# Work moved between VectorE, GpSimd and ScalarE in a group-attention kernel, and transfers in another order

**Trace summary.** One profiled execution on the slowest core, in us unless ns is written; L12 is line 12 of the kernel. 1 busy time (PEld: TensorE's weight loads), 2 busy tenths in 40 slices (PEclk: granted clock), 3 DMA queues, 4 the chain that ended last, 5 costly groups with the idle time before them and its releaser, 6 DMA issues.

```text
span 3624.9 us, 139123 instructions
## 1 busy us (share of the span) xinstructions
PE 3379.0 (93%) x52244; PEld 1632.9 (45%) x52244; DVE 3486.9 (96%) x2253; ACT 2961.5 (82%) x6274; POOL 1856.2 (51%) x779
## 2 busy tenths in 40 slices
PE   2999999999999999999999999999999999999997
PEld 1444444444444444444444444444444444444443
DVE  8899999999999999999999999999999999999995
ACT  2788888888888888888878888888888888888886
POOL 2455554545555455555545555545555555555553
PEclk9999999999999999999999999999999999999998
DMA  5366666666666666666666666666666766666655
GB/s 141 90 157 154 149 158 153 159 151 158 153 160 152 154 159 150 160 150 157 153 154 150 162 151 152 157 151 159 151 158 151 159 151 155 153 150 158 161 133 102
DMA packets 1115266, 547.03 MB, mean 151 GB/s; under 512 B 65712, under 2 KB 1114544, under 8 KB 1114544
## 3 DMA queue, kind: packets, MB, share of 16 engines
q1 hardware_dynamic: 1114544, 537.33, 64.2%
HBM read 268.63 MB, written 268.44 MB: 148 GB/s over the span
## 4 chain that ended last, share of the span: by engine, by line
SPq 62%; issue 20%; PE 8%; DVE 4%; POOL 3%; ACT 2%; DMA 1%; POOLq 0%; ACTq 0%; DVEq 0%
SPq L237 32%; SPq L229 30%; PE conv_ps L689 5%; PE pos_ps L689 2%; POOL gated L277 2%; DVE sp_buf L545 1%; DVE fold L563 1%; ACT sp_buf L333 1%; POOL rstd L266 1%; DVE sums L574 1%; DVE sp_buf L555 1%; DMA out<-sp_buf 1%; ACT junk L397 0%; DVE mx L587 0%; DVE fold L567 0%
## 5 line engine op out<-in xcount | busy, mean ns | idle before, releaser
L689 PE MATMUL conv_ps<-gated,W_conv 64*32 64x512 f32 x49152 | 2849.2, 595 | 76.4 <-ACT sp_buf L333 42.0
L689 PEld LDWEIGHTS conv_ps<-gated,W_conv 64*32 64x32 f32 x49152 | 1168.7, 106 | 1571.1 <-issue 1501.3
L277 POOL TENSOR_TENSOR gated<-gate_w,gate_hr 128x2048 f32<-128x2048 f32 x256 | 919.5, 3614 | 994.8 <-DVE gate_hr L629 986.8
L333 ACT ACTIVATE sp_buf<-conv_ps,weights 128x512 f32<-128x512 f32 x1024 | 690.1, 675 | 411.2 <-DMA out<-sp_buf 220.6
L266 POOL TENSOR_TENSOR rstd<-var_e,consts 128x1 f32<-128x1 f32 x256 | 348.6, 1362 | 686.2 <-ACT var_e L370 686.2
L545 DVE SCALAR_TENSOR_TENSOR sp_buf<-xt,negm,sp_buf 128x2048 f32<-128x2048 f32 x256 | 600.2, 2345 | 57.8 <-ACT sp_buf L387 57.2
L555 DVE SCALAR_TENSOR_TENSOR sp_buf<-sp_buf,kfac,xt 128x2048 f32<-128x2048 f32 x256 | 602.1, 2352 | 9.0
L637 DVE SCALAR_TENSOR_TENSOR gated<-xt,negm,gated 128x2048 f32<-128x2048 f32 x256 | 596.2, 2369 | 7.4 <-POOL gated L277 7.4
L574 DVE TENSOR_REDUCE sums<-xt 128x16 f32<-128x2048 f32 x256 | 583.4, 2280 | 0.0
L587 DVE TENSOR_REDUCE mx<-xt 128x2 f32<-128x4096 f32 x128 | 564.4, 4409 | 0.0
L356 ACT ACTIVATE junk<-sp_buf,negm 128x2048 bf16<-128x2048 f32 x256 | 512.9, 2003 | 39.9 <-ACT share L349 39.0
(11 more groups left out here) (80 smaller groups left out, 1752.2 us busy)
## 6 DMA issues: line engine op xcount, KB each, us to landing
xt<-in_x SPq DMA_DIRECT2D x2048, 128.0 KB, 2.8
out<-sp_buf SPq DMA_DIRECT2D x2048, 128.0 KB, 2.5
weights<-in_by_channel SPq DMA_DIRECT2D x1, 116.5 KB, 2.1
S_chan<-in_same_channel SPq DMA_DIRECT2D x1, 64.0 KB, 1.9
masks<-in_row_masks SPq DMA_DIRECT2D x1, 12.0 KB, 2.0
```

The costliest lines, as they stand in the source:

```text
L277: nc.gpsimd.tensor_tensor(gated[:, d, j, 1:1 + NB, 1:1 + W], gate_w[:, d, j].unsqueeze(1).to_broadcast([P, NB, W]), gate_hr[:, d, j].unsqu ...
L333: nc.scalar.activation(sp_buf[:, g, k * BB:(k + 1) * BB], conv_ps[:, k], ACT.Identity, bias=V["b_s3"], accum_out=sums2).then_inc(evac, 1)
L689: return nc.tensor.matmul(ps, lhsT, rhs, start=start, stop=stop)
```

**Starting point.**

| | before |
|---|---|
| time, median of 3 | 3622.36 us |
| the profiled execution's own time, and its span | 3626.78 us, 3624.9 us |
| busy: TensorE, VectorE, ScalarE, GpSimd | 3379.0, 3486.9, 2961.5, 1856.2 us |
| chain that ended last, by engine | SPq (SyncE's queue of transfers) 62%, issue 20%, PE 8%, DVE 4%, POOL 3%, ACT 2% |
| SyncE in the timeline from 1506.45 us | 16 stores issued in 13.16 us, from 1519.82 us 16 loads issued in 12.55 us |
| granted TensorE clock, mean | 0.982 |
| DMA busy in 1500 to 2000 us | 0.67 of 16 engines, 154 GB/s |
| VectorE waits for ScalarE's sigmoid (L387), 1500 to 2000 us | 6.1 us, 11 times |
| VectorE waits for the column gate (L412), 1500 to 2000 us | 3.1 us, twice |

**Task.**

```python
# x: (8, 512, 128, 128) float32, cut into 256 groups of 16 channels
gx = group_norm(x)                                  # (x - m) * rstd for each group
gap, gmp = mean(gx, (2, 3)), max(gx, (2, 3))
channel_weight = sigmoid(_gn(conv1x1([gap, gmp], w_cc, b_cc)))
hw = conv1x1([mean(gx, 3), mean(gx, 2)], w_s1, b_s1)
pos_h, pos_w = sigmoid(conv1x1(hw_h, w_ph, b_ph)), sigmoid(conv1x1(hw_w, w_pw, b_pw))
sx = conv3x3(gx * pos_h * pos_w, w_s3) + b_s3       # 16 -> 16 channels
spatial_weight = sigmoid(_gn(sx, gn2_w, gn2_b))
out = x + gx * (channel_weight * spatial_weight)
```

**Modification.** The two row sums of a unit (one for each group) become one operation over both groups, which waits for the loads of both. The row gate times rstd is made by GpSimd ahead of its gate products, not by VectorE, and `end_factor` (k) stands between the two gate products. In ScalarE's list the position gates of the next unit stand ahead of the evacuation of the last bank. The eight transfers of a group go out in the order 0, 4, 1, 5, 2, 6, 3, 7. The second group of a unit is finished in another form: ScalarE makes 1 + k s over the gate in place, VectorE multiplies it by (x - m), and then subtracts -m, an operation with one tensor input, where it had multiplied by k and added x.

```diff
...
@@ -158,6 +159,9 @@
         def row_partitions(r):
             at = QUAD * (r // 2) + r % 2
             return slice(at, QUAD * (r // 2 + 1), 2)
+
+
+        ROW_ORDER = [r + half for r in range(RB // 2) for half in (0, RB // 2)]
 
         def later(n, first):
 
@@ -225,7 +229,7 @@
                         come = group(x_g, 2 * v + j)
                         if later(v, XS):
                             sp.wait_ge(final, 2 * (v - XS) + j + 1)
-                        for r in range(RB):
+                        for r in ROW_ORDER:
                             sp.dma_start(xt[row_partitions(r), vs, j], come[r]).then_inc(x_in[vs][j], 16)
 
                 def store(u, s, j):
@@ -266,12 +271,20 @@
                 nc.gpsimd.tensor_tensor(rstd2[:, g:g + 1], var2_e[:, g:g + 1], consts[:, 0:1],
                                         ALU.pow).then_inc(rstd2_done, 1)
 
+            def scaled_row_gate(u, s):
+
+                pool.wait_ge(gates_done, 4 * u + 4)
+                if later(u, 2):
+                    pool.wait_ge(gp_done, 2 * (u - 1))
+                nc.gpsimd.tensor_tensor(gate_hr[:, s % 2], gate_h[:, s % 2],
+                                        rstd[:, s, 0:2].unsqueeze(2).to_broadcast([P, 2, NB]),
+                                        ALU.mult).then_inc(ghr_done, 1)
+
             def gate_products(u, s, j):
 
                 d = s % 2
                 if j == 0:
                     pool.wait_ge(ghr_done, u + 1)
-                    pool.wait_ge(gates_done, 4 * u + 4)
                 if later(u, 2):
                     pool.wait_ge(conv_mm, 8 * (u - 2) + 4 * (j + 1))
                 nc.gpsimd.tensor_tensor(gated[:, d, j, 1:1 + NB, 1:1 + W],
@@ -303,12 +316,14 @@
                 b, sb_ = t - 1, (q - 1) % XS
                 c, sc = t + 2, (q + 2) % XS
                 if real(a):
+                    scaled_row_gate(a, sa)
                     gate_products(a, sa, 0)
+                if real(t):
+                    end_factor(t, q)
+                if real(a):
                     gate_products(a, sa, 1)
                 if real(b):
                     rstd2_power(b, sb_, 0)
-                if real(t):
-                    end_factor(t, q)
                 if real(b):
                     rstd2_power(b, sb_, 1)
                 if real(c) or real(a):
@@ -386,6 +401,14 @@
                 flat = sp_buf[:, g].rearrange("p b w -> p (b w)")
                 nc.scalar.activation(flat, flat, ACT.Sigmoid, scale=scale2[:, g:g + 1],
                                      bias=bias2[:, g:g + 1]).then_inc(sig2, 1)
+
+            def gate_plus_one(u, s):
+
+                flat = sp_buf[:, 2 * (s % 2) + 1].rearrange("p b w -> p (b w)")
+                act.wait_ge(sig2, 2 * u + 2)
+                act.wait_ge(kfac_done, u + 1)
+                nc.scalar.activation(flat, flat, ACT.Identity, scale=kfac[:, s, 1:2],
+                                     bias=consts[:, 8:9]).then_inc(one_plus, 1)
 
             def square1(u, s, j, come):
 
@@ -448,10 +471,10 @@
                 a, sa = t + 1, (q + 1) % XS
                 b, sb_ = t - 1, (q - 1) % XS
                 c, sc = t + 2, (q + 2) % XS
+                if real(a):
+                    gates(a, sa)
                 if real(b):
                     evacuate(b, sb_, 7)
-                if real(a):
-                    gates(a, sa)
                 if real(t):
                     channel_gate(t, q)
                 if real(c):
@@ -482,6 +505,7 @@
                     square2(t, q, 0)
                 if real(b):
                     spatial_gate(b, sb_, 1)
+                    gate_plus_one(b, sb_)
                 if real(t):
                     evacuate(t, q, 6)
 
@@ -542,6 +566,8 @@
                 n = 2 * u + j
                 flat = sp_buf[:, g].rearrange("p b w -> p (b w)")
                 dve.wait_ge(sig2, n + 1)
+                if j == 1:
+                    dve.wait_ge(one_plus, u + 1)
                 nc.vector.scalar_tensor_tensor(flat, xt[:, s, j].rearrange("p b w -> p (b w)"), negm[:, s, j:j + 1],
                                                flat, ALU.add, ALU.mult).then_inc(fin_a, 1)
 
@@ -556,6 +582,13 @@
                                                xt[:, s, j].rearrange("p b w -> p (b w)"),
                                                ALU.mult, ALU.add).then_inc(final, 1)
 
+            def add_mean(u, s, j):
+
+                g = 2 * (s % 2) + j
+                flat = sp_buf[:, g].rearrange("p b w -> p (b w)")
+                dve.wait_ge(fin_a, 2 * u + j + 1)
+                nc.vector.tensor_scalar(flat, flat, negm[:, s, j:j + 1], None, ALU.subtract).then_inc(final, 1)
+
             def fold_columns(u, s):
 
                 if later(u, 1):
@@ -566,16 +599,19 @@
                     dve.wait_ge(pos_mm, u)
                 nc.vector.tensor_tensor(fold4[:], fold8[:, :, 0:4], fold8[:, :, 4:8], ALU.add).then_inc(fold4_done, 1)
 
-            def row_sums(u, s, j, come):
-
-                dve.wait_ge(x_in[s][j], come)
+            def row_sums(u, s, come):
+
+                for j in range(2):
+                    dve.wait_ge(x_in[s][j], come)
                 if later(u, 2):
                     dve.wait_ge(pos_mm, u - 1)
-                nc.vector.tensor_reduce(sums[:, s % 2, j], xt[:, s, j], AX_X, ALU.add).then_inc(sums_done, 1)
+                nc.vector.tensor_reduce(sums[:, s % 2].rearrange("p j b -> p (j b)"),
+                                        xt[:, s].rearrange("p j b w -> p (j b) w"), AX_X,
+                                        ALU.add).then_inc(sums_done, 1)
 
             def totals(u, s):
 
-                dve.wait_ge(sums_done, 2 * u + 2)
+                dve.wait_ge(sums_done, u + 1)
                 if later(u, XS):
                     dve.wait_ge(ch_mm, u - XS + 1)
                 nc.vector.tensor_reduce(all_in[:, s, 2:4], sums[:, s % 2], AX_X, ALU.add).then_inc(tot_done, 1)
@@ -620,16 +656,6 @@
                     dve.wait_ge(final, 2 * (u - XS) + 2)
                 nc.vector.tensor_scalar(negm[:, s], norm_ps[:, 2:4], -1.0, None, ALU.mult).then_inc(negm_done, 1)
 
-            def scaled_row_gate(u, s):
-
-                dve.wait_ge(gates_done, 4 * u + 4)
-                dve.wait_ge(rstd_done, u + 1)
-                if later(u, 2):
-                    dve.wait_ge(gp_done, 2 * (u - 1))
-                nc.vector.tensor_tensor(gate_hr[:, s % 2], gate_h[:, s % 2],
-                                        rstd[:, s, 0:2].unsqueeze(2).to_broadcast([P, 2, NB]),
-                                        ALU.mult).then_inc(ghr_done, 1)
-
             def modulate(u, s, j):
 
                 dve.wait_ge(gp_done, 2 * u + j + 1)
@@ -643,11 +669,7 @@
                 c, sc = t + 2, (q + 2) % XS
                 e, se = t + 3, (q + 3) % XS
                 if real(e):
-                    row_sums(e, se, 0, loads(k, q, 3))
-                if real(a):
-                    scaled_row_gate(a, sa)
-                if real(e):
-                    row_sums(e, se, 1, loads(k, q, 3))
+                    row_sums(e, se, loads(k, q, 3))
                     totals(e, se)
                 if real(c):
                     channel_maxima(c, sc)
@@ -666,7 +688,7 @@
                     fold_columns(e, se)
                 if real(b):
                     gate_x(b, sb_, 1)
-                    add_x(b, sb_, 1)
+                    add_mean(b, sb_, 1)
 
             turns(dve, body)
 
@@ -735,7 +757,7 @@
 
                 def positions():
                     if real(c):
-                        pe.wait_ge(sums_done, 2 * c + 2)
+                        pe.wait_ge(sums_done, c + 1)
                         pe.wait_ge(fold4_done, c + 1)
                         pe.wait_ge(negm_done, c + 1)
                         if later(c, 1):
```

More of the change, by code:

```diff
@@ L97, in conv_attention @@
         kfac = sb("kfac", [P, XS, 2])
-        consts = sb("consts", [P, 8])
+        consts = sb("consts", [P, 9])
         share2 = sb("share2", [P, 4, BANKS])
@@ L149, in conv_attention @@
         fin_a = sem("fin_a")
+        one_plus = sem("one_plus")
         final = sem("final")
@@ L252, in _ @@
             nc.gpsimd.memset(consts[:, 4:8], EPS).then_inc(w_pool, 1)
+            nc.gpsimd.memset(consts[:, 8:9], 1.0).then_inc(w_pool, 1)
             nc.gpsimd.memset(var_e[:], 1.0).then_inc(w_pool, 1)
@@ L255, in _ @@
             nc.gpsimd.memset(late_in[:], 0.0).then_inc(w_pool, 1)
-            pool.wait_ge(w_pool, 6)
+            pool.wait_ge(w_pool, 7)
             pool.wait_ge(w_in, 16 * W_LOADS)
@@ L321, in _ @@
             act.wait_ge(w_in, 16 * W_LOADS)
-            act.wait_ge(w_pool, 6)
+            act.wait_ge(w_pool, 7)
             def evacuate(u, s, n):
@@ L675, in _ @@
             pe.wait_ge(w_dve, 70)
-            pe.wait_ge(w_pool, 6)
+            pe.wait_ge(w_pool, 7)
             nc.tensor.matmul(norm_ps[:, 0:P], M_all[:, :], W_ch_m[:, :], start=True, stop=True)
```

**Estimate beforehand.** VectorE was taken as the bound; of its 1.6 us saving per unit (1.1 + 0.15 + 0.35), 0.7 was expected to arrive, times 128 units 90 us off 3622. Forecast 3532 us, range 3475 to 3605.

**Outcome.** New time over old: 0.9966, so close to no change.

| | before | after |
|---|---|---|
| time, median of 6 runs each | 3622.61 us | 3611.14 us (3606.02 to 3619.73) |
| ratio | | 0.9966, 95% interval 0.9951 to 0.9981 |
| span of the profiled execution | 3624.9 us | 3617.9 us |
| busy: TensorE, VectorE | 3379.0, 3486.9 us | 3379.1, 3296.1 us |
| busy: ScalarE, GpSimd | 2961.5, 1856.2 us | 3206.3, 1764.2 us |

The change makes the kernel faster by 0.34%, 11 us, where 90 us were forecast. VectorE lost 191 us of work and the time hardly moved.

The account below looks back on a forecast made before the run.

Parts of the forecast that it names:

- VectorE bounds the kernel: Steady stretch: VectorE sets the pace, busy 486.68 of 500 us, 27.0 of about 27.8 us per unit.
- SyncE needs about 26 us per unit: SyncE's queue issues a unit's 32 transfers in about 26 us (12.55 + 13.16 in the timeline).
- VectorE saves 1.6 us per unit: VectorE's list per unit: closing operation saves 1.1 us, joined row sums 0.15, row gate and its wait 0.35.
- Part of it turns into waiting for ScalarE's new pass: ScalarE's added pass, about 2.1 us, precedes VectorE's next operation, so part of the saving becomes waiting; 27.1 us per unit expected.
- way to a slower kernel: Added ScalarE pass delays last two evacuations and second group's gate: 28.4 us per unit, 3699 us; slower given 0.09.
- TensorE needs 26.4 us per unit: TensorE's work per unit without any idle takes 26.4 us, so not all of VectorE's saving arrives.
- The alternating order of transfers, priced at nothing: Order of a group's transfers on SyncE's queue: no gain or loss expected.

**Why the prediction was wrong.**

**The main cause.** In the loop, where 114 of the 128 units run, SyncE issues 32 transfers per unit and needs 27.6 us for them, before the change and after it, hardly ever waiting. VectorE's list was 27.0 us of busy time per unit in the same stretch, so both sat near one limit, and the queue was the upper one by a small margin. Between 300 and 3400 us the queue waited for other engines 4.1 us in all before and 11.0 after. Shortening VectorE's list moved nothing there: 27.66 us per unit before, 27.67 after. With the stores cut from 16 to 14 per unit and nothing else touched, the changed kernel took 3488 us instead of 3611; with two of the loads issued by GpSimd instead of SyncE, same bytes, it took 3534 us.

**VectorE bounds the kernel: wrong.** The prediction took the busiest engine, 97% of a stretch, for the bound. The same two reliefs of the queue in the kernel before (14 stores per unit; two loads issued by GpSimd where it was idle) gave 3590 and 3593 us, 27.4 us per unit. That is the next limit, most likely VectorE's list, busy over 98% of the time there. It lay only 0.3 us per unit under the queue's, but under it.

**SyncE needs about 26 us per unit: wrong, and this is the step that failed.** The number was made of one group of 16 stores, 13.16 us, and one of 16 loads, 12.55 us, which happened to be among the short ones. The means are 13.63 and 13.01 us, and the gaps between the groups, with some 3 us at the edge of the loop in every sixth unit, add 1.01 us: 27.6 us. So a queue that was priced at 26 us, clear of the 27.8 us of a unit, was the unit's own time, and no saving on an engine could show. The page said it too: in the chain that ended last, SyncE's queue held 62%, VectorE 4%. The prediction had this figure before it and gave it no weight.

**VectorE saves 1.6 us per unit: right.** The closing operation of the second group, now with one tensor input, took 1286 ns (1.2 us had been estimated), the joined sums 4412 ns (4409), and VectorE's busy time fell by 191 us, 1.5 us per unit. The estimate came from two operations over 128 elements in the preamble, 228 and 291 ns, whose distance of 63 ns was taken for half of the 143 ns that 128 elements cost; it is 0.44 of them, which would have given 1.3 us. The Trainium skill says in "VectorE: DVE Perf Modes", section "Mode 2×_2P — use both read ports for one tensor", that an fp32 operation with one tensor source in SBUF can go at twice the rate of one with two. The trace agrees, 1286 ns against 2352 for 2048 elements.

**Part of it turns into waiting for ScalarE's new pass: seen, but not the limit.** VectorE waited 207 us for that pass. With the pass cut to 64 of 2048 elements, ScalarE had 208 us less to do and the kernel took 3595 us, 16 us less. (The prediction's way to a slower kernel took ScalarE's idle time as 4.6 us per unit; its own 27.8 less 23.1 give 4.7.) An idle time names the last thing waited for, not what holds the whole pipeline.

**TensorE needs 26.4 us per unit: too high, and not reached in the loop.** Outside the loop, where issues are 0.66 us apart instead of 0.76, units went from 27.0 to 25.6 us, with TensorE busy 77.00 of 77 us. That is twice the gain per unit that was forecast (0.7 us), on a few units only, and it is where the measured gain arose.

**The alternating order of transfers, priced at nothing: agrees.** The time in issuing per unit of the loop was 20.8 us before and 20.7 after, summed over the issues of 300 to 3400 us. No run changed the order alone.

**What to carry to other kernels.**

Treat an issuing queue as an engine with a list of its own: add up its issues and gaps over many periods, its loop edge included, and compare the sum with the period; if it hardly ever waits, it binds, whatever the engines' busy shares say. When several lists lie within 3% of the period, the shortening of one is worth no more than its distance to the next, so price the change by the second-longest list first. Move work to an idle engine only in a gap of its chain: issued by GpSimd in the kernel before, the same two loads cost 181 us in one place of its list and gained 40 us in another.

**What the runs showed of the hardware.**

- An issue of 128 KB (256 runs of 512 B) with addresses from registers takes one slot of 0.76 us of SyncE's queue in the median, 0.66 us with fixed addresses. The issue instruction itself has a median of 578 ns and now and then takes much longer (up to 1816 ns among the stores of 1500 to 2000 us after). Between 300 and 3400 us 9% of the issues took over 1 us, before and after, and all time above 577 ns comes to 2.4 to 2.5 us of the 27.6 per unit. What makes the long ones was not tried.
- Issuing the same transfer from GpSimd took 605 ns each in its list, and the landing took 3.6 us in the median, against 3.0 for the loads that SyncE issued in the same run. The time fell although the bytes were the same. The Trainium skill says in "DMA: Bandwidth & Descriptors", section "Issuing engines are not separate DMA queues", that transfers run on the same 16 DMA engines whichever engine starts them, and that starting them on several saves only the time to initiate them, "which is usually small relative to the DMA itself". Here this time was the limit: two of 32 issues moved were worth 77 us.
- GpSimd's product for k (128x2) took 1866 ns behind a power and 192 ns between two products. Not all of these 1.7 us was gained: the gate products took 4046 ns in the mean after the change and 3614 before, 0.9 us more per unit for the two, and GpSimd's busy time fell by 92 us, 0.7 us per unit, with 71 us of the row gate's product added. In the loop SyncE's queue set the time, so none of this shows in it.
- At an edge of the loop TensorE stood still for 3.4 us before and 2.8 after (from 1559 and 1556 us), and behind the pause its granted clock was 0.57 in the mean of 4 us in both kernels (1.2 GHz, the lower of its two levels, for most of them), then 1.00 again. The 144 matmuls behind the pause took 10.00 us, where 192 took 10.89 in other places.
